# Two layers with experts on one core: the second experts' weights are turned in other stages, and the second router is rewritten

### What does this kernel compute?

```python
# layer 1, feed-forward: two experts per token, h is the normalized and modulated x
scores = h @ gate_w.T                                   # [2048, 8]
vals, idx = jax.lax.top_k(scores, 2)
mask1 = (vals[:, 0:1] - scores) / jnp.maximum(abs(scores), vals[:, 0:1]) > 0.02
m1 = softmax(where(mask1, -inf, scores))[idx[:, 0]]
mask2 = (vals[:, 1:2] - scores) / jnp.maximum(abs(scores), vals[:, 1:2]) > 0.02
m2 = softmax(where(is_top1 | mask2, -inf, scores))[idx[:, 1]]
hid = silu(einsum('th,efh->etf', h, w1)) * einsum('th,efh->etf', h, w3)   # w1, w3: [8, 512, 256]
y = einsum('etf,ehf->eth', hid, w2)                                      # w2: [8, 256, 512]
x = x + gb * einsum('te,eth->th', coef, y)              # coef: m1, m2 at the chosen experts
```

### Which lines change?

Experts 1's turned weights get a place of their own for the whole second part of the kernel, and the raw weights lie in parts of it that are still unused, or in the table of rotations once that has been read. Of the 48 halves, 12 are turned behind the last expert of experts 0, 12 at the start of the mixing layer (ten before ScalarE's first normalization and two after its third), 16 in the mixing layer's output loop, one per tile, and 8 in router 1. Router 1 computes the logits directly with tokens on the partitions, finds the two largest by reductions over all tiles at once, does both choices in one instruction where it can, and issues the first two gathers itself. The weights of the tokens are worked out by VectorE at the start of experts 1, and their move to the slots (32 products on TensorE) stands behind the third block's products.

```diff
+def turn_half(nc, k, bank, n):
+    e, m, half = n // 6, n // 2 % 3, n % 2
+    raw = raw_of(k, e)
+    for j in range(4):
+        if m < 2:
+            src = 1024 * m + D * j + P * half
+        else:
+            src = 2048 + F1 * (j % 2) + P * (2 * half + j // 2)
+        last = nc.tensor.transpose(bank[:, P * j:P * (j + 1)], raw[:, src:src + P], k.ident[:, :])
+    return last
+
+
+BY_DVE0 = 6
+IN_TAIL, AT_START, REST = 12, 24, 40
+
+def gather_row1(nc, k, b):
+    nc.gpsimd.indirect_dma_start(
+        out=k.xb[:, b % 2, :], out_offset=None, in_=k.h_rows,
+        in_offset=bass.IndirectOffsetOnAxis(ap=k.tok_of[:, b:b + 1], axis=0)).then_inc(k.x_in1[b % 2], 16)
...
 # experts 0
                 load_weights0(sp, k, a, e, e % 2)
+                if e >= 4:
+                    load_raw(sp, k, a, e - 4)
...
             expert(E // 2 - 1, 1, False)
+            for n in range(IN_TAIL):
+                if n % 6 == 0:
+                    pe.wait_ge(k.raw_in[n // 6], 48)
+                if n >= 6:
+                    pe.wait_ge(k.w_dve if n % 2 else k.w_act, (n - 6) // 2 + 1)
+                turn_half(nc, k, ring[n % 6], n).then_inc(k.w_done, 1)
...
 # router 1, TensorE
-                for t in range(KH):
-                    last = nc.tensor.matmul(plT[0:E, :], gT[:, t, :], hT[:, q % 2, t, :],
-                                            start=(t == 0), stop=(t == KH - 1))
-                last.then_inc(lT_done, 1)
...
                 for i in range(TQ):
-                    last = nc.tensor.transpose(plog[:, TQ * q + i, :], lT[0:E, q % 2, P * i:P * (i + 1)],
-                                               k.ident[0:E, 0:E])
+                    for t in range(KH):
+                        last = nc.tensor.matmul(plog[:, TQ * q + i, :], hT[:, q % 2, t, P * i:P * (i + 1)], gT[:, t, :],
+                                                start=(t == 0), stop=(t == KH - 1))
                 last.then_inc(log_done, 1)
...
-                if q == 1:
-                    pe.wait_ge(hT_ready, 2 * (q + 1))
-                    turn_weights(0)
...
-            turn_weights(1)
-            turn_weights(2)
...
+            for n in range(REST + 2, HALVES):
+                if n == 6 * (E - 1):
+                    pe.wait_ge(k.raw_in[E - 1], 48)
+                pe.wait_ge(k.w_act, n - 1 - BY_DVE0)
+                turn_half(nc, k, ring[n % 2], n).then_inc(k.w_done, 1)
...
 # router 1, VectorE
-            for i in range(NT):
-                last = nc.vector.max(top[:, i, :], logits[:, i, :])
...
-                last = nc.vector.max_index(top_i[:, i, :], top[:, i, :], logits[:, i, :])
...
+            for j in range(2):
+                s = lg if j == 0 else rest
+                step(nc.vector.reduce_max(top[:, j, :], s[:, :, :], AX.X))
+                step(tt(pri[:, :, :], s[:, :, :], last_bcast(top[:, j, :], E), ALU.is_equal))
+                step(tt(pri[:, :, :], pri[:, :, :], bcast(desc[:, :], NT), ALU.mult))
+                step(nc.vector.reduce_max(best[:, :], pri[:, :, :], AX.X))
+                step(tt(oh[:, j, :, :], bcast(desc[:, :], NT), last_bcast(best[:, :], E), ALU.is_equal))
...
+            step(nc.vector.tensor_copy(inv[:, :], pinv[:, 0:NB]))
+            step(stt(k.slot1[:, :], pinv[:, NB:2 * NB], float(P), inv[:, :], ALU.mult, ALU.add))
+            ts(k.tok_of[:, :], k.slot1[:, :], -1.0, 0.0, ALU.add, ALU.max).then_inc(tok_ready, 1)
...
 # router 1, GpSimd
+            pool.wait_ge(kept_h, 16 * NC)
+            pool.wait_ge(tok_ready, 1)
+            for b in range(2):
+                gather_row1(nc, k, b)
...
 # mixing layer, ScalarE
+            for n in range(IN_TAIL, AT_START - 2):
+                keep_half(n)
             outer(0)
             outer(1)
             outer(2)
+            for n in range(AT_START - 2, AT_START):
+                keep_half(n)
             nested(0)
...
 # mixing layer, TensorE, output loop
                 last.then_inc(y_done, 1)
+                n = AT_START + i
+                if n % 6 == 0:
+                    pe.wait_ge(k.raw_in[n // 6], 48)
+                if i >= 2:
+                    pe.wait_ge(k.w_act, n - 1 - BY_DVE0)
+                turn_half(nc, k, ring[n % 2], n).then_inc(k.w_done, 1)
...
 # experts 1, TensorE
-            slot_weights()
             transpose_rows(0, 0)
             body(0, 0, True, head=True)
             body(0, 1, True)
-            with pe.Fori(1, PAIRS) as i:
+            body(1, 0, False)
+            slot_weights()
+            body(1, 1, False)
+            with pe.Fori(2, PAIRS) as i:
...
 # experts 1, VectorE
+            rows_of_slots()
+            token_weights()
             for b in range(NB):
                 gate(b)
                 if b + 2 < NB:
                     up_weights(b + 2)
+                if b == 0:
+                    weight_codes()
+                if b == 1:
+                    slot_weights()
```

More of the change, by code:

```diff
@@ L1284, in _ @@
                                                    k.w0[:, b:b + 1], gate, ALU.mult, ALU.mult).then_inc(o_copied, 1)
+            for n in range(1, IN_TAIL, 2):
+                dve.wait_ge(k.w_done, n + 1)
+                nc.vector.tensor_copy(half_of(k, n), ring[n % 6][:, :]).then_inc(k.w_dve, 1)
         @block.gpsimd
@@ L1308, in phase_router1 @@
     ctx = ExitStack()
-    L = "r1_"
-    gate_w = a.L1_ffn_gate_w
     with ctx:
         def sb(name, shape, dt=FP):
[L1313 to L1318, removed]
+            return ctx.enter_context(nc.sbuf_tensor("r1_" + name, shape, dt))
@@ L1319, in phase_router1, with psum @@
+        def psum(name, shape):
+            return ctx.enter_context(nc.psum_tensor("r1_" + name, shape, FP))
+        tp = [[psum(f"tp{s}{t}", [P, QC]) for t in range(KH)] for s in range(2)]
+        plog, prt = psum("plog", [P, NT, E]), psum("prt", [P, 2, NT * E])
+        pinv, pw = psum("pinv", [P, QC]), psum("pw", [P, QC])
+        ring = [pinv, pw]
         gT = sb("gT", [P, KH, E])
         hT = k.hT1[:, :].rearrange("p (s t n) -> p s t n", s=2, t=KH)
-        plT = ctx.enter_context(nc.psum_tensor(L + "plT", [P, QC], FP))
@@ L1322, in phase_router1 @@
[L1322 to L1339, removed]
-        cnt_i = sb("cnt_i", [P, E], mybir.dt.int32)
[L1341 to L1344, removed]
@@ new lines, in phase_router1 @@
+        best, pri, rest = sb("best", [P, NT]), sb("pri", [P, NT, E]), sb("rest", [P, NT, E])
+        desc, iota_b, iota_pos = sb("desc", [P, E]), sb("iota_b", [P, NB]), sb("iota_pos", [P, BLK])
+        iota_end, iota_hi, tok1 = sb("iota_end", [P, NB]), sb("iota_hi", [P, 2 * NT]), sb("tok1", [P, 1])
+        cont, chosen = sb("cont", [P, E, NT]), sb("chosen", [P, NT, E], BF)
+        tot, run, rank = sb("tot", [P, E, NT]), sb("run", [P, E, NT]), sb("rank", [P, NT, E])
+        cnt_i = sb("cnt_i", [P, E], mybir.dt.int32)
@@ L1466, in _ @@
-            nc.tensor.matmul(prank[:, :, :].rearrange("p i e -> p (i e)"), k.before[:, :], rhs, start=True, stop=True)
-            nc.tensor.matmul(ptot[:, :, :].rearrange("p i e -> p (i e)"), k.ones_bf[:, :], rhs,
-                             start=True, stop=True).then_inc(rank_done, 1)
-            for e in range(3, 6):
-                turn_weights(e)
-            pe.wait_ge(inv_ready, 1)
-            pe.wait_ge(lT_ready, NC)
-            for n in range(2 * NT):
-                j, i = divmod(n, NT)
-                last = nc.tensor.matmul(plT[:, 0:2 * NB], at_pos[:, j, i, :],
-                                        code_of[:, j, i, :, :].rearrange("p s b -> p (s b)"),
-                                        start=(n == 0), stop=(n == 2 * NT - 1))
+                    logits(q - 1)
@@ new lines, in _ @@
+            logits(NC - 1)
+            pe.wait_ge(chosen_ready, 1)
+            rhs = chosen[:, :, :].rearrange("p i e -> p (i e)")
+            nc.tensor.matmul(prt[:, 0, :], k.before[:, :], rhs, start=True, stop=True)
+            nc.tensor.matmul(prt[:, 1, :], k.ones_bf[:, :], rhs, start=True, stop=True).then_inc(rank_done, 1)
+            for n in range(REST + 2, HALVES):
[3 more added lines that the diff above has]
+                turn_half(nc, k, ring[n % 2], n).then_inc(k.w_done, 1)
@@ L1479, in _ @@
+            pe.wait_ge(k.w_act, HALVES - BY_DVE0)
+            pe.wait_ge(code_ready, 1)
+            for j in range(2):
+                pe.wait_ge(pos_ready, j + 1)
+                for i in range(NT):
+                    last = nc.tensor.matmul(pinv[:, 0:2 * NB], k.at_pos[:, j, i, :],
+                                            code_of[:, j, i, :, :].rearrange("p s b -> p (s b)"),
+                                            start=(j == 0 and i == 0), stop=(j == 1 and i == NT - 1))
             last.then_inc(inv_done, 1)
-            for e in range(6, E):
-                turn_weights(e)
@@ L1483, in _ @@
         @block.scalar
         def _(act):
-            def copy_weights(e):
-                for m in range(3):
-                    act.wait_ge(w_done, 3 * e + m + 1)
```

(175 more changed lines are left out.)

281 lines of the change are left out of this document (106 added, 175 removed).

### Where does the old version spend its time?

How to read it: one execution, slowest core, us unless ns; L and a number is a source line. 1 busy time by engine, 2 the same in 40 slices (tenths; PEclk the granted TensorE clock), 3 DMA queues, 4 the chain that set the end, 5 groups by cost and what they waited for, 6 DMA issues and landing times. The chain is left out here.

```text
span 1137.8 us, 24938 instructions
## 1 busy us (share of the span) xinstructions
PE 983.3 (86%) x9971; PEld 644.0 (57%) x9975; DVE 643.7 (57%) x1703; ACT 524.7 (46%) x820; POOL 303.9 (27%) x350
## 2 busy tenths in 40 slices
PE   7789999999999999866799999187766799999994
PEld 4324334544444444442477777164535699999993
DVE  5588999998899796655200000575748433333330
ACT  4425567778766867643112222273055433333330
POOL 2101411011100111310334331346510145544542
PEclk9889999999999999989699999688887799999997
DMA  5880000000000000029235452300076422233233
GB/s 187 180 158 2 3 2 3 2 3 3 3 2 2 3 2 2 3 85 360 66 101 162 125 149 46 86 1 0 1 241 217 148 47 47 46 48 49 46 46 92
DMA packets 61739, 78.81 MB, mean 69 GB/s; under 512 B 12096, under 2 KB 52928, under 8 KB 61200
## 3 DMA queue, kind: packets, MB, share of 16 engines
q1 hardware_dynamic: 48576, 59.44, 17.6%
q0 software_dynamic: 12544, 17.57, 8.7%
q10 hardware_dynamic: 528, 0.52, 0.1%
HBM read 58.12 MB, written 21.36 MB: 70 GB/s over the span
## 5 line engine op out<-in xcount | busy, mean ns | idle before, releaser
L594 ACT ACTIVATE k_prob<-f_s 128x1024 f32<-128x1024 f32 (+3 forms) x320 | 270.2, 897 | 119.0 <-PE f_s L432 118.4
L654 DVE TENSOR_REDUCE k_mpart<-f_r 128x1 f32<-128x512 f32 x384 | 250.6, 685 | 33.8 <-PE f_r L375 31.5
L375 PE MATMUL f_r<-k_ks,k_qs 112*32 112x512 bf16 (+3 forms) x2560 | 210.9, 356 | 20.8 <-DMA k_qs<-q_dram 8.0
L432 PE MATMUL f_s<-k_qs,k_ks 114*32 114x512 bf16 (+3 forms) x2560 | 173.7, 349 | 1.9 <-ACT k_prob L594 1.3
L850 POOL TENSOR_SCALAR_AFFINE_SELECT k_prob<-k_prob 128x256 f32<-128x256 f32 x128 | 51.5, 409 | 380.1 <-ACT k_prob L594 378.9
L448 PE MATMUL f_o<-k_prob,k_vaug 128*32 128x512 f32 (+3 forms) x1280 | 145.8, 529 | 1.5 <-POOL k_prob L850 1.4
L375 PEld LDWEIGHTS f_r<-k_ks,k_qs 112*32 112x32 bf16 x2560 | 69.4, 95 | 136.2 <-DVE k_mpart L654 56.6
L651 DVE CUSTOM_DVE_ANT_0 k_unread<-f_r,k_causal 128x128 bf16<-128x128 f32 (+3 forms) x256 | 121.2, 484 | 17.0 <-PE f_r L375 15.8
L432 PEld LDWEIGHTS f_s<-k_qs,k_ks 114*32 114x32 bf16 x2560 | 64.6, 97 | 78.8 <-issue 27.3
L2182 DVE TENSOR_TENSOR mid<-silu_g,e_u 128x512 f32<-128x512 f32 x39 | 26.8, 688 | 126.5 <-PE e_u L2087 126.5
L1283 DVE SCALAR_TENSOR_TENSOR outr<-p_o,k_w,k_mod 128x256 f32<-128x256 f32 x16 | 7.7, 484 | 137.5 <-PE p_o L1235 137.5
(11 more groups left out here) (366 smaller groups left out, 1313.3 us busy)
## 6 DMA issues: line engine op xcount, KB each, us to landing
r_raw<-in_L_ffn_w_dram SPq DMA_DIRECT2D x24, 512.0 KB, 5.8
k_wi<-in_L_ffn_wi_dram SPq DMA_DIRECT2D x8, 1024.0 KB, 5.8
k_wo_e<-in_L_ffn_wo_dram SPq DMA_DIRECT2D x8, 1024.0 KB, 9.5
k_qs<-q_dram SPq DMA_DIRECT2D x6, 768.0 KB, 9.8
sum<-k_x SPq DMA_DIRECT2D x8, 512.0 KB, 6.9
q_dram<-k_room SPq DMA_DIRECT2D x12, 256.0 KB, 9.1
h_rows<-k_h SPq DMA_DIRECT2D x4, 512.0 KB, 6.8
k_rot_t<-in_rot_t_dram SPq DMA_DIRECT2D x1, 2048.0 KB, 14.5
```

The costliest lines, as they stand in the source:

```text
L375: last = nc.tensor.matmul(dst[32 * j:32 * (j + 1), :], qs[0:KROWS, c, GH * g + hs, q0:q0 + 32], ks[0:KROWS, QC * ck:QC * ck + w], start=Tr ...
L432: last = nc.tensor.matmul(sc[h % 2][32 * j:32 * (j + 1), i, off:QC], ks[0:KALL, k0:k0 + 32], qs[0:KALL, c, GH * g + 2 * pair + i, off:QC], ...
L594: nc.scalar.activation(prob[:, u % 2, 2 * pair:2 * pair + 2, off:QC], sc[h % 2][:, :, off:QC], ACT.Exp, scale=HD ** -0.5).then_inc(e_done, 1)
L654: nc.vector.reduce_max(mpart[:, s % 2, hs, t, ck:ck + 1], bank(r)[:, 0:w], AX.X).then_inc(ring_used[r % RING], 1)
```

### How long did it take before?

| | |
|---|---|
| median of 3 runs | 1145.43 us |
| profiled execution | 1139.73 us, its span 1137.8 us |
| TensorE products busy | 983.3 us (86%) |
| VectorE busy | 643.7 us (57%) |
| ScalarE busy | 524.7 us (46%) |
| end of experts 0 (TensorE goes on) | 722.9 us |
| first instruction of router 1 (VectorE) | 827.8 us |
| first expert product of experts 1 | 903.7 us |

### What was predicted before the run?

A serial chain was taken as the bound: logits, VectorE's routing, gather, first expert block, with TensorE far from full. About 32 us removed less 6 coming back gave about 26 us faster: 1119 us, range 1108 to 1129.

### Did it help?

New time over old: 0.9837, so faster.

| | before | after |
|---|---|---|
| median, runs on the same chip | 1143.23 us | 1124.85 us (1123.91 to 1125.95) |
| ratio | | 0.9837 (95%: 0.9813 to 0.986) |
| span of the profiled execution | 1137.8 us | 1122.1 us |

The change made the kernel 18.4 us faster; 26 were forecast, and 1124.85 us lies inside the range of 1108 to 1129. The gain is 1.6% (1.4 to 1.9), clear of noise.

The account below looks back on a forecast made before the run.

Parts of the forecast that it names:

- The routing chain: VectorE's steps in router 1 from logits to token indices: about 20 us instead of 32.5, indices at about 866 us instead of 887.
- The logits: Router 1: last logits about 9 us earlier, by turning no weights between the quarters and making logits in one step.
- From the indices to the first product: Router 1's end to experts 1: indices at about 866 us, first product near 871.5 us with early gathers; 5.5 us forecast.
- What comes back: Time the moved work adds in experts 0's tail, the mixing layer and experts 1: 6 us against the 32 removed.
- Stages ahead of the router: Costs before router 1: +0.5 us in experts 0's tail, +2 at the first normalization, +1.5 in the output loop.
- Experts 0 and their tail: Behind experts 0, twelve halves fit roughly in TensorE's 8.0 us of idling for the scatters: +0.5 us.
- The mixing layer: ScalarE's ten copies overfill the 6.9 us before its first normalization, +2 us; the output loop adds +1.5 us.
- the output loop: Mixing layer: four transposes more with each tile's products, whose 9.0 us per 32 were taken as mostly TensorE's: +1.5 us.
- Experts 1: After router 1: the slots' weights, before hidden under the first gather, now stand between products, +2 us.
- The slots' weights: In experts 1: 1.9 us of work, before hidden under the first gather, now between products, +2 us.

### Why the forecast had the right sign and too large a gain

**The main cause.** Two chains ended within 12 us of each other at the end of the second router: the indices were ready at 887.2 us and VectorE's last step at 893.1 us, the last expert's weights only at 898.8 us. The change takes the weights out of the router and shortens VectorE's chain, and neither alone gives the gain. With the weights moved alone the part of the kernel behind the attention took 10.0 us less (1130.14 us in all; the old routing steps then opened the barrier, near 890 us); with the rewriting alone it took 8.4 us more (1149.74 us; the last weights were turned 6.6 us later than before); with both, 19.0 us less (635.0 to 616.0 us), 18.4 by the timed medians. So the rewriting's 9.0 us are there only because the weights are gone. The forecast had this right: weights and indices both held the experts, and both had to come forward.

**The routing chain** was forecast at 20 us instead of 32.5; it took 20.1. This step was right: counting the small instructions that leave, and keeping the large comparisons at their old durations, gave the size.

**The logits** are the step that failed. Forecast: 9 us earlier, by turning no weights between the quarters and by making the logits in one step. Measured: 3.9 us (27.1 to 23.2 us after the router's start). With the weights moved alone, and the logits made as before, they came 4.5 us earlier; so the one step, which had to bring the other half, brought nothing in the profiled execution (0.6 us later). The forecast gave its products no price. Each has 8 moving columns but loads a 128x128 block as the stationary side, and the trace shows two instructions for each: the 32 instructions of the last two quarters took 6.83 us, 0.21 us apiece at 1.2 GHz, with TensorE's weight loads busy 9.86 of 10 us there. And the clock fell from 2.4 to 1.2 GHz while these products were issued: with 32 transposes put ahead of the quarters it was at full speed until the second of them, it fell all the same, and the last 32 instructions took 6.83 us again. With the old form put back (8 stationary columns, 512 moving) it stayed at 2.4 GHz, and the logits were ready 21.0 us after the start. That is 6.1 us earlier than before the change, so the new form explains 2.2 of the 5.1 us that are missing; the rest was forecast too large in either form. The size also differs between executions: in one with the same router up to the logits (only the gathers behind it moved) the clock was at 1.2 GHz throughout, and they came 26.3 us after the start. The Trainium skill, on the page "TensorE: Matmul & The Clock Gate" (section "Step-by-step: what each phase is for"), says that loading the stationary side takes a time that grows with its columns and not with its rows. The traces agree on the columns: in two stretches of 4 us in which TensorE was wholly busy, weight loads were busy 4.00 us in the new form and 1.26 us in the old one, transposes included. On the rows, 128 in both forms, no run here shows it.

**From the indices to the first product** the forecast had 5.5 us and the kernel took 7.9. The gain of issuing two gathers inside the router was not one: the engines went on only 2.5 us after the second gather had been issued. With the gathers back behind the barrier the first product came 5.4 us after the indices.

**What comes back** was forecast at 6 us and measured at 5.8; that the sum came right is luck, as the shares are others. Stages ahead of the router: 4 forecast, 2.8 measured. Experts 0 and their tail took 2.6 of these: the last product of experts 0 ended 1.3 us later, and the tail to the barrier got 1.2 us longer. The mixing layer, forecast at 3.5, took only 0.3: the ten copies just fitted (0.22 us of idling left before the normalization), and the output loop took 22.6 instead of 22.3 us. It had been read as mostly TensorE's; but VectorE was busy 20.1 us of it and TensorE 16.7, and the transposes went into TensorE's gaps (20.6 busy after). Experts 1: 2 us forecast, 2.9 measured. The slots' weights took 1.89 and pushed the next block back by 1.7; and the first block's products ran at half speed for longer (3.78 and 2.89 us for its two groups of 16, 3.23 and 2.45 before, 1.95 later), 1.0 us in all. What made experts 0 longer, some 0.2 us more between each two experts, stays open.

In sum: 32 less 6 was forecast, 24.8 less 5.8 came. The shortfall lies in the router: about 5 us in the logits and 2.4 us from the indices to the first product.

### What carries over to other kernels?

Where two chains end close together, price the change of each alone and of both: here one half alone was worth 10 us, the other less than nothing, both together 19. Price a product by the side that is loaded as well as by the side that moves, at the clock that a trace shows for such products. And before moving a transfer ahead of a barrier, look at what the barrier then waits for: a stage in which the transfer used to overlap other first steps may lose more than its latency.

### What did the hardware show that was not expected?

TensorE's granted clock fell from 2.4 to 1.2 GHz during 8-column products although the engine was busy all the time (0.50 over a stretch with 9.96 of 10 us busy), and stayed at 2.4 GHz with 512-column products that left it idle now and then (1.00, 6.18 of 7 us busy). In another execution it stayed at half speed through all four quarters (0.50 over 17 us, 16.42 of them busy), for a cause that stays open.

Behind two indirect gathers (loads of rows by index) TensorE went on 2.5 us after the second one's issue; behind ScalarE's last copy of weights, in the kernel before, TensorE went on within 0.3 us (898.78 to 899.09 us).
